# Four heads at a time through four PSUM banks in the second layer's attention, an eighth bank after the first layer, and new planner ranks

## The chip, the cores and the metric

The kernel runs on one core of a Trainium2 chip. The time is device microseconds (us) of one execution. Three runs of the kernel before gave 568.88 us as median (568.84 to 570.18). The execution that the profiler recorded took 571.18 us, of which 569.4 us lie between its first and its last instruction (the span). All rows below are of that execution.

The engines: PE (TensorE) multiplies matrices and writes only to PSUM, a memory of eight banks of 512 f32 columns in 128 partitions; DVE (VectorE) and ACT (ScalarE) read PSUM and compute; POOL (GpSimd) works on SBUF; SP issues the DMAs. "PEld" is PE's weight load. PE's clock has two levels here, 1.2 and 2.4 GHz; the profile gives the granted clock of a stretch as a share of the upper one.

## The reference

Two transformer blocks run one after the other over x (4 batches, 256 tokens, 128 channels) with a context (4 x 256 tokens, 96 channels). Each has self-attention, cross-attention to the context and a gated feed-forward, each behind a layer norm and with a residual:

```python
x = attn(ln1(x), ln1(x)) + x
x = attn(ln2(x), context) + x
a, gate = split(ln3(x) @ Wp + bp)
x = (a * gelu(gate)) @ W2 + b2 + x

# attn, 16 heads: softmax(q k^T / sqrt(dhead)) v, then the output projection
```

The first block ("first layer") has 16 heads of 64 channels; the second block ("second layer") has 16 heads of 8 channels, and its weights go through an 8-bit quantization first. All of it is f32; the kernel splits operands into a rounded part and a rest (hi and lo) and adds three products where it needs the precision.

## The kernel before

**Units.** One attention of one batch is a unit: units 0 to 3 are the first layer's self-attention of batches 0 to 3, units 4 to 7 its cross-attention, 8 to 11 and 12 to 15 the same of the second layer. Beside them are two feed-forwards per batch. Batches don't depend on each other; within a batch everything is a chain: self, cross, feed-forward, self, cross, feed-forward.

**The steps of a second-layer unit** (function `second_layer` of the planner, lines 144 to 189; the instructions are in the engines' loops further down). A norm (DVE, POOL, DVE), a transpose `hT` on PE (line 930), the projections `qk` and `v` on PE (lines 894 to 896), then by pairs of heads, eight pairs:

- `smax`, line 992: four matmuls on PE with 32 contraction rows each, two heads at a time, into two PSUM banks. DVE takes the negated maxima out of the two banks (line 809, tile negmax_l).
- `mT`, line 1002: the maxima of four pairs are transposed on PE and copied by ACT (tile max_rows_l).
- `st`, lines 1024 and 1028: two matmuls that put the negated maxima into the banks, and four that add the scores. ACT takes the exponentials out (line 702, tile p).
- `pv`, line 1059: products of the exponentials with v, two pairs at a time; then ACT `u`, transposes `uT` (line 1105), a normalization on DVE, `oT` (line 1112) and the output projection `wo` (line 1077).

A head has its 32 rows at partitions 0, 32, 64 or 96: a pair of heads takes two of PE's four row groups, either 0 and 32 or 64 and 96, by the parity of the pair. The first layer's heads are wider (64 rows, lines 982, 912, 916; products at line 1041; output projection at line 1069).

**Banks.** Banks 0 to 6 are handed out by the planner, in adjacent pairs (`b2`) or singly (`b1`). Bank 7 (`LB`) holds only the first layer's row sums (line 1050); after the last reciprocal of a first-layer unit (step `rcp` of unit 7, DVE) nothing uses it.

**What sets the order.** `make_plan` (lines 56 to 305) is a list scheduler in the kernel's own program, run when the kernel is built. Every step is a job with an engine, a cost, a rank, predecessors, and slots that it takes and frees. Whenever an engine is free, the ready job with the lowest rank whose slots are free comes next; on PE and ACT a job of another mode (full array, 64 rows, 32 rows, 32 columns; exp or gelu) gets an addition to its rank. Ranks are numbers at lines 33 to 38: a start for each unit (`AT`) and each feed-forward (`FF_AT`), and offsets of the steps within a unit. The result is a fixed order of instructions on each engine and a fixed bank for each step. On the chip each engine goes through its list in order and waits on semaphores; before PE writes a bank it waits until that bank's former holder has been read out (`claim`, called at line 925).

Of the kernel before, what the change touches and what calls it, by code (L numbers as in the profile page):

```python
# [20 lines left out]
PAIRS = H // 2  # L21
# [11 lines left out]
AT = [-3.9, 44.2, 71.6, 104.5, 138.7, 183.8, 207.4, 241.8] + [385.5, 399.3, 427.0, 449.5] + [422.1, 509.5, 419.3, 536.2]  # L33
FF_AT = [46.9, 256.1, 333.0, 290.1, 173.3, 272.2, 320.0, 328.5]
QK_AT, QK_GAP, V_AT, SM_AT, SM_GAP, MT_AT, WO_AT = -26.38, 6.26, -7.13, -19.18, 5.51, -11.43, 64.2
G1, ST1, SPARE = 3.28, 25.72, 3
LATENCY = {"PE": 0.22, "ACT": 0.12, "DVE": 0.12, "POOL": 0.15, "SP": 0.1}
SWITCH = {"PE": (0.2, 24.4), "ACT": (1.3, 7.3)}
# [17 lines left out]
def make_plan():  # L56
# [87 lines left out]
    def second_layer(u, at):  # L144
# [23 lines left out]
        for p in range(PAIRS):  # L168
            rank = at + ST1 + G1 * p
            job("PE", "st", u, p, 0.5, rank, [("ACT", ("mT", u, p // 4))] + ([("PE", ("st", u, p - 1))] if p else []), "row32",  # L170
                takes=[("b2", ("st", u, p)), ("p", ("st", u, p))], frees=[("qk", ("qk", u, 0))] if p == 7 else [])
            job("ACT", "st", u, p, 1.06, rank, [("PE", ("st", u, p))], "exp", frees=[("b2", ("st", u, p))])
# [72 lines left out]
    def choose(pool):  # L245
        some = vacant["bank"]
        if pool == "b2":
            return next(((k, k + 1) for k in some if k + 1 in some), None)
        if pool == "b1":
            lone = [k for k in some if k - 1 not in some and k + 1 not in some]  # L250
            return lone[-1:] or (some[-1:] if len(some) >= SPARE else None)
        return vacant[pool][:1] or None

    while True:
        for e in engines:
            if free_at[e] > now + 1e-9:
                continue
            best = None
            for key in ready[e]:
                j = jobs[key]  # L260
                if any(choose(pool) is None for pool, _ in j.takes):
                    continue
                score = j.rank + (SWITCH[e][1] if j.mode and mode[e] and j.mode != mode[e] else 0.0)
                if best is None or score < best[0]:
# [6 lines left out]
            for pool, owner in j.takes:  # L271
                real = "bank" if pool in ("b1", "b2") else pool
                slot[real, owner] = tuple(choose(pool))
                prior[real, owner] = []
                for k in slot[real, owner]:
# [4 lines left out]
            extra = SWITCH[e][0] if e in SWITCH and j.mode and j.mode != mode[e] else 0.0  # L280
            mode[e] = j.mode or mode[e]
            free_at[e] = now + extra + j.cost
            order[e].append(j.step)
            spans[key] = (now, free_at[e])
            events.append((free_at[e], count, "own", key))
            events.append((free_at[e] + LATENCY[e] + j.lands, count + 1, "others", key))
            count += 2
        if not events:
            break
        event = min(events)  # L290
        events.remove(event)
        now, _, kind, key = event
        for f in followers[key]:
            same = f[0] == key[0] and key[0] != "SP"
            if same == (kind == "own"):
                left[f].discard(key)
                if not left[f]:
                    ready[f[0]].append(f)
        if kind == "others":
            for pool, owner in jobs[key].frees:  # L300
                real = "bank" if pool in ("b1", "b2") else pool
                vacant[real] += slot[real, owner]
                vacant[real].sort()
    assert len(spans) == len(jobs), [key for key in jobs if key not in spans]
    return order, slot, prior, spans
# [8 lines left out]
def build(nc, x_in, ctx_in, w3_in, wo_in, wp_in, w2_in, l1_in, ff1_in, ff2_in, cols_in, rows_in, out):  # L314
    order, slot, prior, _ = make_plan()
# [9 lines left out]
    with ctx:  # L325
# [99 lines left out]
        def wait_drained(eng, *steps):  # L425

            name = steps[0][0]
            if name == "pv":
                steps = [("u", u, i if u < 8 else i // 2) for _, u, i in steps]
            eng.wait_ge(drained[name], max(nth[DRAINED_BY[name], s] for s in steps) + 1)  # L430
# [224 lines left out]
        def _(act):  # L655
            for s in order["ACT"]:
# [42 lines left out]
                elif name == "st":  # L699
                    k = at("p", s)  # L700
                    wait_made(act, s)
# [27 lines left out]
        def _(v):  # L729
# [13 lines left out]
            for s in order["DVE"]:  # L743
# [56 lines left out]
                elif name == "smax":  # L800
                    wait_made(v, s)
# [84 lines left out]
        def _(pe):  # L886
# [35 lines left out]
            for s in order["PE"]:  # L922
                name, u, i = s
                if ("bank", s) in slot:
                    claim(s)
# [59 lines left out]
                elif name == "smax":  # L985
                    k, c = at("qk", ("qk", u, 0)), i // 2
                    wait_drained(pe, ("qk", u, 0), ("qk", u, 1))
                    sides = sides_of(s)
                    for ic in range(2):
                        for side in range(2):  # L990
                            r = 32 * (2 * (i % 2) + side)
                            ins = pe.matmul(sides[side][:, ic * T:ic * T + T],  # L992
                                            QKh[r:r + 32, k, c // 2, c % 2, ic * D:ic * D + D],
                                            QKl[r:r + 32, k, c // 2, c % 2, :], start=True, stop=True, tile_position=(r, 0))
# [23 lines left out]
                elif name == "st":  # L1018
                    k, kc, c = at("qk", ("qk", u, 0)), at("ctx", ("qk", u, 0)), i // 2
                    wait_drained(pe, ("mT", u, i // 4))  # L1020
                    sides = sides_of(s)
                    heads = [slice(32 * (2 * (i % 2) + side), 32 * (2 * (i % 2) + side) + 32) for side in range(2)]
                    for side, r in enumerate(heads):
                        pe.matmul(sides[side], SEL[r, c % 2:c % 2 + 1].to_broadcast([32, D]), MX1[r, kc, i // 4, :].unsqueeze(1).to_broadcast([32, 2, T]),  # L1024
                                  start=True, stop=False, skip_group_check=True, tile_position=(r.start, 0))
                    for jc in range(2):
                        for side, r in enumerate(heads):
                            ins = pe.matmul(sides[side][:, jc * T:jc * T + T], QKl[r, k, c // 2, c % 2, jc * D:jc * D + D],  # L1028
                                            QKh[r, k, c // 2, c % 2, :], start=False, stop=True, skip_group_check=True,
                                            tile_position=(r.start, 0))  # L1030
# [118 lines left out]
```

## Time and profile before

| | |
|---|---|
| median of three runs | 568.88 us (568.84 to 570.18) |
| profiled execution | 571.18 us, span 569.4 us |
| PE busy | 495.4 us, 87% of the span |
| DVE busy | 324.4 us, 57% |
| ACT busy | 297.8 us, 52% |
| POOL busy | 244.8 us, 43% |
| PE's mean granted clock | 0.913 |

How to read it: PE is the busiest engine, but its busy time is an average over stages. It also counts time at the lower clock, and matmuls that run side by side in different row groups count once. The span can be cut at three instructions: 60 us, about where the start is over; 334.3 us, where the first layer's last products with v (line 1041, unit 7) begin; and 545.1 us, where the second layer's last products with v (line 1059, unit 15) begin.

### The profile page before, as it was taken

What the parts mean: (1) busy time and instruction counts of PE and PEld (TensorE: products, weight loads), DVE (VectorE), ACT (ScalarE), POOL (GpSimd) and SP (SyncE); (2) the same over time, 40 slices, a digit from 0 to 9 for tenths busy, and PEclk for the clock granted to TensorE, in tenths of its full rate; (3) what the DMA queues carried; (4) which work ended last, traced back from release to release, by engine and by line L of the source; (5) the groups of instructions that cost most, each with busy time, mean ns of one, the idle gap of its engine ahead of it and who ended that gap; (6) DMA issues with size and microseconds to landing.
All of it is one profiled execution on the core that took longest, in us unless ns stands there. A gap on an engine that the chain in (4) does not pass through costs nothing. (4 is left out here: it accounts for less than half of the span.)

```text
span 569.4 us, 12590 instructions
## 1 busy us (share of the span) xinstructions
PE 495.4 (87%) x5104; PEld 385.8 (68%) x5104; DVE 324.4 (57%) x485; ACT 297.8 (52%) x394; POOL 244.8 (43%) x315
## 2 busy tenths in 40 slices
PE   0884999999999697989999988899889899998884
PEld 0773866877878576768778868676566565686564
DVE  5789565555484463662664177814675754585532
ACT  3642545454664352545655644466277465736661
POOL 6346889636574699893374833201110101110010
PEclk9979899999999897988999998779598896988898
DMA  8500002012130120300201203000000000000000
GB/s 274 168 2 1 1 17 61 2 27 52 41 75 1 34 43 15 92 9 3 69 8 34 45 3 75 2 1 2 1 1 2 1 1 1 1 11 10 1 2 18
DMA packets 11944, 17.17 MB, mean 30 GB/s; under 512 B 880, under 2 KB 9936, under 8 KB 11888
## 3 DMA queue, kind: packets, MB, share of 16 engines
q1 hardware_dynamic: 11888, 16.37, 10.9%
q8 instruction: 42, 0.69, 0.5%
q14 instruction: 14, 0.11, 0.1%
HBM read 15.71 MB, written 0.66 MB: 29 GB/s over the span
## 5 line engine op out<-in xcount | busy, mean ns | idle before, releaser
L702 ACT ACTIVATE p<-banks 128x1024 f32<-128x1024 f32 x128 | 126.7, 1026 | 72.6 <-PE banks L916 35.9
L586 POOL TENSOR_TENSOR p_sum<-p 128x512 f32<-128x512 f32 x64 | 82.8, 1294 | 48.5 <-PE banks L1050 20.8
L809 DVE TENSOR_REDUCE negmax<-banks 128x4 f32<-128x1024 f32 x64 | 75.3, 1219 | 34.9 <-PE banks L982 34.9
L809 DVE TENSOR_REDUCE negmax_l<-banks 128x4 f32<-128x1024 f32 x64 | 75.5, 1218 | 12.2 <-PE banks L992 12.2
L597 POOL TENSOR_SCALAR var_eps<-bn_mv 128x2 f32<-128x2 f32 x24 | 6.2, 260 | 176.7 <-DVE bn_mv L775 176.1
L1041 PE MATMUL banks<-p,v 128*32 128x256 f32 x1024 | 61.9, 382 | 0.0
L894 PE MATMUL banks<-h_hi,wqkv_hi 128*128 128x256 f32 x176 | 55.6, 316 | 6.8 <-DVE h_lo L788 3.9
L708 ACT ACTIVATE u<-banks 128x512 f32<-128x512 f32 x48 | 28.6, 599 | 59.1 <-PE banks L1041 41.8
L794 DVE TENSOR_TENSOR qk_lo<-banks,qk_hi 128x1024 fp32r<-128x1024 f32 x32 | 39.0, 1221 | 30.0 <-ACT qk_hi L675 30.0
L895 PE MATMUL banks<-h_hi,wqkv_lo 128*128 128x256 f32 x176 | 52.5, 298 | 0.0
L896 PE MATMUL banks<-h_lo,wqkv_hi 128*128 128x256 f32 x176 | 52.3, 297 | 0.0
L675 ACT ACTIVATE qk_hi<-banks 128x1024 fp32r<-128x1024 f32 x32 | 32.8, 1025 | 31.5 <-PE banks L896 31.4
L592 POOL TENSOR_TENSOR u<-u,r 128x512 f32<-128x512 f32 x32 | 41.1, 1284 | 18.9 <-DMA r<-r_scratch 16.6
L894 PEld LDWEIGHTS banks<-h_hi,wqkv_hi 128*128 128x128 f32 x176 | 36.3, 206 | 12.6 <-issue 4.9
L1041 PEld LDWEIGHTS banks<-p,v 128*32 128x32 f32 x1024 | 30.0, 109 | 21.4 <-issue 1.5
L1059 PE MATMUL banks<-p,v_l 128*32 128x256 f32 x512 | 42.1, 464 | 1.0 <-ACT p L702 0.9
L992 PE MATMUL banks<-qk_lo,qk_hi 32*128 32x256 f32 x256 | 30.9, 353 | 10.8 <-DVE negmax_l L809 5.4
L1069 PE MATMUL banks<-wo,u 128*128 128x128 f32 x256 | 35.5, 305 | 3.6 <-POOL u L592 3.6
L1069 PEld LDWEIGHTS banks<-wo,u 128*128 128x128 f32 x256 | 34.3, 219 | 4.7 <-issue 4.2
L895 PEld LDWEIGHTS banks<-h_hi,wqkv_lo 128*128 128x128 f32 x176 | 36.6, 208 | 0.2
L896 PEld LDWEIGHTS banks<-h_lo,wqkv_hi 128*128 128x128 f32 x176 | 36.5, 207 | 0.0
L912 PE MATMUL banks<-max_rows,max_select 64*128 64x512 f32 x128 | 29.3, 449 | 7.8 <-DVE qk_lo L794 5.5
(169 smaller groups left out, 1059.2 us busy)
## 6 DMA issues: line engine op xcount, KB each, us to landing
r<-r_scratch SPq DMA_DIRECT2D x16, 512.0 KB, 6.5
wqkv_lo_raw<-in_wq SPq DMA_DIRECT2D x2, 512.0 KB, 7.2
wo<-in_wo SPq DMA_DIRECT2D x2, 512.0 KB, 8.1
wqkv_lo_raw<-in_wk SPq DMA_DIRECT2D x1, 512.0 KB, 5.1
wqkv_lo_raw<-in_wv SPq DMA_DIRECT2D x1, 512.0 KB, 5.9
wp_lo_raw<-in_wp SPq DMA_DIRECT2D x1, 512.0 KB, 13.4
r_scratch<-r_rows SPq DMA_DIRECT2D x32, 4.0 KB
wqkv_lo_raw<-in_ff_t SPq DMA_DIRECT2D x1, 512.0 KB, 3.4
```

The source lines that it names most:

```text
L586: g.tensor_tensor(PS[:, k, :, :], Pr[:, kp, :, 0:T], Pr[:, kp, :, T:2 * T], ALU.add).then_inc(ps_done, 1)
L592: g.tensor_tensor(U[:, k, :, :], U[:, k, :, :], R[:, 2 * i:2 * i + 2, :], ALU.mult).then_inc(norm_done, 1)
L675: act.activation(QKh[:, k, :, :, :].rearrange("p a b c -> p a (b c)"), pair_of(s), ACT.Copy).then_inc(qk_rounded, 1)
L702: act.activation(Pr[:, k, :, :], pair_of(s), ACT.Exp, scale=float(DH0 if u < 8 else DH1) ** -0.5).then_inc(drained["st"], 1)
L794: ins = v.tensor_tensor(lo, pair_of(s), hi.bitcast(F32), ALU.subtract)
L809: v.tensor_reduce(dst.rearrange("p i s -> p s i"), src, AX.X, ALU.max, negate=True).then_inc(drained["smax"], 1)
L894: pe.matmul(dst, w[0], m[0], start=True, stop=False, skip_group_check=True)
L895: pe.matmul(dst, w[1], m[0], start=False, stop=False, skip_group_check=True)
L896: return pe.matmul(dst, w[0], m[1], start=False, stop=True, skip_group_check=True)
L1041: ins = pe.matmul(bank[32 * c:32 * c + 32, kk * T:kk * T + T], V[:, i // 2, jc, col:col + 32], Pr[:, kp, c // 2, jc * T:jc * T + T], start ...
L1059: ins = pe.matmul(bank[32 * c:32 * c + 32, (i % 2) * T:(i % 2) * T + T], V1[:, kc, jc, 4 * i + c, :], Pr[:, at("p", ("st", u, 2 * i + c // ...
L1069: ins = pe.matmul(bank[:, t * D:t * D + D], U[:, at("u", ("pv", u, p // 2)), p % 2, t * D:t * D + D], Wo[:, p, :], start=(p == 0), stop=(p ...
```

## The change

**The products.** In the second layer `smax` and `st` become one job for four heads (two pairs) on PE. It claims the banks of both pairs, four in all, and issues the matmuls of the four heads head by head, so that the four row groups follow each other; one semaphore increment at the end serves both pairs. DVE's maxima and ACT's exponentials stay as they were, one instruction for each pair; the first of a chunk now also waits for the second pair's matmuls. The number of matmuls is unchanged.

**The bank.** When `rcp` of unit 7 is done, the planner adds bank 7 to the banks that it hands out. The first step that takes it waits for that reciprocal.

**The planner.** All ranks are new: the second layer's steps and the feed-forwards now have starts below most of the first layer's, so they go first as soon as they are ready. A single bank may be taken when two (before: three) are free. PE may be left idle for a short time rather than switch modes, if a job of the present mode with a lower rank is about to become ready. The planner's own reckoning of PE's time takes a clock into account. These only choose the order.

```diff
-AT = [-3.9, 44.2, 71.6, 104.5, 138.7, 183.8, 207.4, 241.8] + [385.5, 399.3, 427.0, 449.5] + [422.1, 509.5, 419.3, 536.2]
+AT = [-10.4, 32.5, 69.5, 113.0, 145.0, 175.6, 211.8, 236.9] + [-113.2, -68.7, -46.5, -37.5] + [-64.7, -20.6, -55.5, -45.8]
...
-G1, ST1, SPARE = 3.28, 25.72, 3
+G1, ST1, SPARE = 5.21, 24.55, 2
...
-        for p in range(PAIRS):
-            rank = at + 5 + G1 * p
-            job("PE", "smax", u, p, 0.26, rank, [("DVE", ("qk", u, 0)), ("DVE", ("qk", u, 1))], "row32",
-                takes=[("b2", ("smax", u, p))])
-            job("DVE", "smax", u, p, 1.22, rank, [("PE", ("smax", u, p))], frees=[("b2", ("smax", u, p))])
+        for c in range(4):
+            rank = at + 5 + 2 * G1 * c
+            job("PE", "smax", u, c, 0.28, rank, [("DVE", ("qk", u, 0)), ("DVE", ("qk", u, 1))], "row32",
+                takes=[("b2", ("smax", u, p)) for p in (2 * c, 2 * c + 1)])
+            for p in (2 * c, 2 * c + 1):
+                job("DVE", "smax", u, p, 1.22, rank + 0.1 * (p % 2), [("PE", ("smax", u, c))], frees=[("b2", ("smax", u, p))])
...
+    def released(key):
...
+        if key == ("DVE", ("rcp", 7, 0)):
+            yield "bank", NBANK
+            holder["bank", NBANK] = key[1]
...
+            if e == "PE" and PATIENCE and j.mode != mode[e] and mode[e] and j.rank > PATIENT and soon(e, now + PATIENCE, best[0]):
+                continue
...
-                if ("bank", s) in slot:
+                if name in ("smax", "st") and u >= 8:
+                    claim((name, u, 2 * i))
+                    claim((name, u, 2 * i + 1))
+                elif ("bank", s) in slot:
                     claim(s)
...
-                    sides = sides_of(s)
+                    sides = sides_of((name, u, 2 * i)) + sides_of((name, u, 2 * i + 1))
                     for ic in range(2):
-                        for side in range(2):
-                            r = 32 * (2 * (i % 2) + side)
...
+                        for head in range(4):
+                            r = 32 * head
+                            ins = pe.matmul(sides[head][:, ic * T:ic * T + T],
+                                            QKh[r:r + 32, k, i // 2, i % 2, ic * D:ic * D + D],
+                                            QKl[r:r + 32, k, i // 2, i % 2, :], start=True, stop=True, tile_position=(r, 0))
...
-                    for side, r in enumerate(heads):
-                        pe.matmul(sides[side], SEL[r, c % 2:c % 2 + 1].to_broadcast([32, D]), MX1[r, kc, i // 4, :].unsqueeze(1).to_broadcast([32, 2, T]),
+                    heads = [slice(32 * head, 32 * head + 32) for head in range(4)]
+                    for side, r in zip(sides, heads):
+                        pe.matmul(side, SEL[r, i % 2:i % 2 + 1].to_broadcast([32, D]), MX1[r, kc, i // 2, :].unsqueeze(1).to_broadcast([32, 2, T]),
                                   start=True, stop=False, skip_group_check=True, tile_position=(r.start, 0))
```

In the changed kernel the lines are others: maxima products 1052 (before 992), negated maxima 1084 (1024), scores 1088 (1028), second layer's products with v 1119 (1059), transposed maxima 1062 (1002), normed input 990 (930), first layer's output projection 1129 (1069), feed-forward's last product 1157 (1097).

What the change makes of the order on PE, around the first layer's last output projection (tiles wo and u). Before, the second layer's first unit is at its maxima (tile qk_lo) there, and its scores (max_rows_l, then qk_hi) begin just behind:

```order
L992 MATMUL banks<-qk_lo,qk_hi 128x256 x4
L1097 MATMUL banks<-w_0,g_t 128x128 x8
L992 MATMUL banks<-qk_lo,qk_hi 128x256 x16
L1069 MATMUL banks<-wo,u 128x128 x16
L992 MATMUL banks<-qk_lo,qk_hi 128x256 x4
L1024 MATMUL banks<-max_rows_l,max_select 128x512 x2
L1028 MATMUL banks<-qk_hi,qk_lo 128x256 x4
L992 MATMUL banks<-qk_lo,qk_hi 128x256 x8
L1024 MATMUL banks<-max_rows_l,max_select 128x512 x2
L1028 MATMUL banks<-qk_hi,qk_lo 128x256 x4
```

In the changed kernel the same place looks like this:

```order
L1119 MATMUL banks<-p,v_l 32x256 x8
L1084 MATMUL banks<-max_rows_l,max_select 128x512 x4
L1088 MATMUL banks<-qk_hi,qk_lo 128x256 x8
L990 MATMUL banks<-ident,xhat 128x128 x2
L1052 MATMUL banks<-qk_lo,qk_hi 128x256 x16
L1119 MATMUL banks<-p,v_l 32x256 x8
L1129 MATMUL banks<-wo,u 128x128 x16
L1062 MATMUL banks<-ident,negmax_l 98x128 x2
L1052 MATMUL banks<-qk_lo,qk_hi 128x256 x8
L1084 MATMUL banks<-max_rows_l,max_select 128x512 x4
L1088 MATMUL banks<-qk_hi,qk_lo 128x256 x8
```

Maxima come in groups of eight matmuls, scores in groups of four and eight. The second layer is much further on at this place: unit 8 is done, and unit 9 is at its products with v.

DVE at the start of the program, before: the first input's rest (h_lo), a statistic of the second layer's weights (quant_scalars), then the rests of the first projections (qk_lo) and the maxima (negmax). The split of the context (ctx_hi, ctx_lo, with the memsets ahead of it) comes only behind those maxima:

```order
L788 TENSOR_TENSOR h_lo<-h_lo_raw,h_hi 128x256
L772 BN_STATS bn_stats<-x 128x6
L773 BN_STATS bn_stats<-x 128x6
L774 BN_AGGR bn_mv<-bn_stats 128x2
L775 BN_AGGR bn_mv<-bn_stats 128x2
L858 TENSOR_REDUCE quant_scalars<-l1w 128x6 x2
L858 TENSOR_REDUCE quant_scalars<-l1w 96x2 x2
L859 COPY quant_scalars<-quant_scalars 128x1
L794 TENSOR_TENSOR qk_lo<-banks,qk_hi 128x1024 x3
L783 TENSOR_SCALAR xhat<-x,bn_mv,rstd 128x128 x2
L794 TENSOR_TENSOR qk_lo<-banks,qk_hi 128x1024
L809 TENSOR_REDUCE negmax<-banks 128x2x2 x8
```

In the changed kernel, from the second norm's statistics on:

```order
L831 BN_AGGR bn_mv<-bn_stats 128x2
L832 BN_AGGR bn_mv<-bn_stats 128x2
L806 MEMSET ctx_hi 32x1024
L806 MEMSET ctx_lo 32x1024
L808 MEMSET wqkv_hi 32x2048
L808 MEMSET wqkv_lo 32x2048
L809 MEMSET negmax_l 128x784
L810 CAST ctx_hi<-ctx_lo_raw 96x1024
L812 TENSOR_TENSOR ctx_lo<-ctx_lo_raw,ctx_hi 96x1024
L840 TENSOR_SCALAR xhat<-x,bn_mv,rstd 128x128 x2
L851 TENSOR_TENSOR qk_lo<-banks,qk_hi 128x1024
```

The context's split now stands ahead of the first qk_lo, whose banks PE needs for its next projections.

## Rows read from the trace of the kernel before

**Rows 1.** Windows: busy us of each engine, with instructions; granted clock, DMA.
```profile
0.00:60.00 60.00, 34.34 (x270) 28.27 (x272) 43.64 (x72) 26.13 (x30) 33.93 (x58) 0.90 0.33 105
60.00:334.30 274.30, 257.69 (x2988) 205.55 (x2986) 143.83 (x191) 140.52 (x180) 185.39 (x210) 0.97 0.14 33
334.30:545.10 210.80, 188.42 (x1743) 138.92 (x1743) 129.40 (x201) 124.00 (x171) 23.64 (x45) 0.85 0.03 8
545.10:569.40 24.30, 14.98 (x112) 13.09 (x112) 7.54 (x22) 7.17 (x15) 1.84 (x4) 0.93 0.03 11
```

**Rows 2.** Groups by line: count, busy us, mean ns, idle before and releasers.
```profile
L702 ACT ACTIVATE p<-banks 128x1024 f32<-128x1024 f32 x128 | 126.7, 1026 | 72.6 <-PE banks L916 35.9 <-PE banks L1028 35.1
L809 DVE TENSOR_REDUCE negmax_l<-banks 128x4 f32<-128x1024 f32 x64 | 75.5, 1218 | 12.2 <-PE banks L992 12.2
...
L1024 PE MATMUL banks<-max_rows_l,max_select 32*128 32x512 f32 x128 | 31.4, 555 | 4.3 <-DVE negmax_l L809 2.3 <-ACT p L702 2.0
L992 PE MATMUL banks<-qk_lo,qk_hi 32*128 32x256 f32 x256 | 30.9, 353 | 10.8 <-DVE negmax_l L809 5.4 <-ACT p L702 3.9 <-DVE qk_lo L798 1.1
```

**Rows 3.** Timeline of PE, scores of two pairs one behind the other: start, us.
```profile
386.81 0.49 PE L1024 MATMUL banks<-max_rows_l,max_select 32*128 32x512 f32 x2
...
387.38 0.39 PE L1024 MATMUL banks<-max_rows_l,max_select 32*128 32x512 f32 x2
...
387.93 0.44 PE L930 MATMUL banks<-ident,xhat 128*128 128x128 f32 x2
```

**Rows 4.** Timeline of PE, scores of two pairs side by side.
```profile
377.32 0.52 PE L1024 MATMUL banks<-max_rows_l,max_select 32*128 32x512 f32 x4
377.65 0.42 PE L1028 MATMUL banks<-qk_hi,qk_lo 32*128 32x256 f32 x8
```

**Rows 5.** Timeline of PE, maxima products of three pairs, then of one.
```profile
465.90 0.94 PE L992 MATMUL banks<-qk_lo,qk_hi 32*128 32x256 f32 x12
466.77 1.07 PE L1059 MATMUL banks<-p,v_l 128*32 128x256 f32 x16
467.77 0.50 PE L992 MATMUL banks<-qk_lo,qk_hi 32*128 32x256 f32 x4
```

**Rows 6.** Timeline of PE, a score pair at the lower clock.
```profile
472.29 0.79 PE L1024 MATMUL banks<-max_rows_l,max_select 32*128 32x512 f32 x2 [0.34 <-DVE negmax_l L809]
...
473.42 0.79 PE L1024 MATMUL banks<-max_rows_l,max_select 32*128 32x512 f32 x2
```

**Rows 7.** Timeline of PE, a gate projection at full clock.
```profile
375.76 0.28 PE L896 MATMUL banks<-h_lo,wp_hi 128*128 128x256 f32 x1
375.88 0.28 PE L894 MATMUL banks<-h_hi,wp_hi 128*128 128x256 f32 x1
```

**Rows 8.** Timeline of DVE: first and last instruction of the context's split.
```profile
40.51 0.91 DVE L749 MEMSET ctx_hi<- 32x1024 f32 x1 [0.27 <-issue]
...
48.73 2.19 DVE L755 TENSOR_TENSOR ctx_lo<-ctx_lo_raw,ctx_hi 96x1024 fp32r<-96x1024 f32 x1
```

**Rows 9.** Waits of PE: whom it waited for; us in total, times, longest.
```profile
PE banks L912 <- DVE qk_lo L794: 5.5, 1, 5.5
```

**Rows 10.** Timeline of PE: steps of batch 3's and batch 2's chains.
```profile
354.79 0.38 PE L1069 MATMUL banks<-wo,u 128*128 128x128 f32 x1
454.68 0.63 PE L930 MATMUL banks<-ident,xhat 128*128 128x128 f32 x2
498.96 0.58 PE L1077 MATMUL banks<-l1w 128*128 128x128 f32 x1
552.43 0.35 PE L1077 MATMUL banks<-l1w 128*128 128x128 f32 x1 [0.52 <-ACT l1w L720]
```

**Rows 11.** Windows as in rows 1, two stretches of the second layer.
```profile
360.00:380.00 20.00, 18.05 (x132) 12.99 (x132) 10.90 (x16) 12.66 (x18) 2.76 (x6) 0.66 0.00 1
...
400.00:420.00 20.00, 16.77 (x128) 12.63 (x121) 13.87 (x21) 8.49 (x13) 1.81 (x4) 0.68 0.00 1
```

More of the change, by code:

```diff
@@ L243, in make_plan, with choose @@
     events, count, now, spans = [], 0, 0.0, {}
[L245 to L252, printed above, removed]
+    def choose(takes, some):
+        got, left_of = [], {}
+        for pool, owner in takes:
+            real = "bank" if pool in ("b1", "b2") else pool
+            free = left_of.setdefault(real, list(some[real]))
+            if pool == "b2":
+                k = next((k for k in free if k + 1 in free), None)
+                new = None if k is None else [k, k + 1]
+            elif pool == "b1":
+                lone = [k for k in free if k - 1 not in free and k + 1 not in free]
+                new = lone[-1:] or (free[-1:] if len(free) >= SPARE else None)
+            else:
+                new = free[:1]
+            if not new:
+                return None
+            for k in new:
+                free.remove(k)
+            got.append((real, owner, new))
+        return got
@@ new lines, in released, with clocked @@
+    def released(key):
+        for pool, owner in jobs[key].frees:
+            real = "bank" if pool in ("b1", "b2") else pool
+            for k in slot[real, owner]:
+                yield real, k
+        if key == ("DVE", ("rcp", 7, 0)):
+            yield "bank", NBANK
+            holder["bank", NBANK] = key[1]
+    def clocked(start, cost):
+        t, work = start, cost
+        while work > 1e-9:
+            n = int(t / WINDOW + 1e-9)
+            while len(speed) <= n:
+                load = streamed[len(speed) - 1] / WINDOW
+                speed.append(1.0 if load > (0.85 if speed[-1] < 1 else 0.45) else 0.5)
+                streamed.append(0.0)
+            step = min(work / speed[n], (n + 1) * WINDOW - t)
+            streamed[n] += step
+            t, work = t + step, work - step * speed[n]
+        return t
@@ new lines, in soon @@
+    def soon(e, until, score):
+        some = {real: list(v) for real, v in vacant.items()}
+        over = set()
+        for t, _, kind, key in events:
+            if t <= until:
+                over.add((kind, key))
+                if kind == "others":
+                    for real, k in released(key):
+                        some[real].append(k)
+        for v in some.values():
+            v.sort()
+        for key, after in left.items():
+            j = jobs[key]
+            if key[0] == e and key not in spans and j.mode == mode[e] and j.rank < score:
+                if all(("own" if f[0] == e else "others", f) in over for f in after) and choose(j.takes, some):
+                    return True
+        return False
@@ L260, in make_plan @@
                 j = jobs[key]
-                if any(choose(pool) is None for pool, _ in j.takes):
-                    continue
                 score = j.rank + (SWITCH[e][1] if j.mode and mode[e] and j.mode != mode[e] else 0.0)
-                if best is None or score < best[0]:
+                if (best is None or score < best[0]) and choose(j.takes, vacant) is not None:
                     best = (score, key)
@@ L279, in make_plan @@
                     holder[real, k] = owner
[L280 removed]
+            cost = j.cost + (SWITCH[e][0] if e in SWITCH and j.mode and j.mode != mode[e] else 0.0)
             mode[e] = j.mode or mode[e]
[L282 removed]
+            free_at[e] = clocked(now, cost) if e == "PE" else now + cost
             order[e].append(j.step)
@@ L427, in wait_drained @@
             name = steps[0][0]
+            if name == "rcp":
+                eng.wait_ge(r_done, nth["DVE", steps[0]] + 1)
+                return
             if name == "pv":
```

58 lines of the change are left out of this document (28 added, 30 removed).

## The prediction

> **What bounds the kernel now.** I read four views: the busy times in stretches of the span, the groups by line, PE's timeline where the changed products stand, and its list of waits. In the stretches [rows 1], look at PE's busy time and its clock. From 60 to 334.3 us, the first layer's part, PE is busy 257.7 of 274.3 us at 0.97 of full clock: there it is the bound. From 334.3 to 545.1, nearly all second layer, it is busy 188.4 of 210.8 us but at a clock of 0.85, while DVE has 129.4 and ACT 124.0 us of work, about 60%. So PE bounds this stretch too, partly by slowness: 22.4 us idle, and its work would be 188.4 x 0.85 = 160 us at full clock. The last 24.3 us are the end of one batch's chain.
>
> In the groups [rows 2], the second layer's pair products wait little for banks: 4.3 us before the scores' first matmuls (line 1024) and 10.8 before the maxima's (992), 15.1 us in all, 0.12 us for each of 128 jobs. What these jobs cost is their own time.
>
> **Four heads at once.** Two score pairs one behind the other take 386.81 to 387.93, 1.12 us until the next work starts [rows 3]. Two pairs can already run side by side before the change: at 377.32 four line-1024 matmuls stand together, then eight of line 1028, and all is over at 377.65 + 0.42 = 378.07, after 0.75 us [rows 4]. The saving on a chunk of four heads is therefore at least 0.37 us; I take 0.40, since the next work could start before the last matmul ends. For the maxima, three pairs take 465.90 to 466.77, 0.87 us [rows 5]; the timeline's starts show the first two of them side by side, so a chunk costs what one pair does, about 0.43, and that is the saving. The other pair there, alone, lasts 0.50 against 0.94 for the three [rows 5].
>
> Of 32 chunks of scores six already run four abreast by chance, and six of the maxima; 26 are left of each. 26 x (0.40 + 0.43) = 21.6 us at full clock, and at the stretch's 0.85 it is 25.4 us. Bounds: 0, if PE would only wait instead, and 43 us, if all of it ran at the lower clock, where a score pair takes 472.29 to 473.42, 1.13 us, twice as long [rows 6].
>
> **What banks and waits add.** A chunk claims four banks, so PE waits for the later of two readers. Behind it in PE's queue stands everything, and DVE and ACT wait for that. At worst each of the 64 chunks waits for one more exponential (1.03 us) or reduction (1.22) [rows 2]: 64 x 1.1 = 70 us. At best the 15.1 us of waiting in [rows 2] goes. What speaks for the better side is the new order: around the first layer's last output projection, maxima, scores and products of two or three units alternate, so that PE has other work while a chunk's four banks are read, and from there on there are eight banks instead of seven. I take the value nearest to the row, a gain of 6 of the 15 us. DVE's second reduction of a chunk waits for nothing new.
>
> **What moves.** Ahead of the first layer's last products with v, the changed order has, beyond what stood there before: two projections (24 matmuls), two v products (12), gate and hidden projection of one feed-forward (24), at 0.12 us from start to start [rows 7], 7.2 us; five chunks of maxima at 0.44, 2.2 us; two of scores at 0.75, 1.5 us; two products with v at about 1.07 [rows 5], 2.1 us; and four small transposes, about 0.3 each by the start of one in [rows 3], 1.2 us. Together 14.2 us. At 0.97 clock that lengthens the first stretch by 14.6 us; at 0.85 it shortens the second by 16.7.
>
> **The start.** DVE splits the context from 40.51 to 48.73 + 2.19 = 50.92, 10.4 us [rows 8]. Before, PE's longest wait for DVE in mid-program came of it: 5.5 us for a qk_lo [rows 9]. The change puts the split, and the weights' statistic, ahead of the first qk_lo, while PE can fill only three bank pairs and then stops. The same 10.4 us of DVE stand in its queue either way, and DVE is the fullest engine there, 43.6 of 60 us [rows 1]: what the first maxima lose, the later ones win back. I cost it at nothing; bounds are a gain of 5.5 us and a loss of 10.4, if the cover (the later DVE work moving up) fails.
>
> **The sum.** Against the profiled execution's span: 569.4 + 14.6 - 16.7 - 25.4 - 6.0 = 535.9 us; the last 24.3 us have the same steps as before (products with v, feed-forward, output projection, feed-forward). The median of the runs, 568.88, lies 0.5 us below that span, so I predict 535.4, or 535.
>
> **A chain as a check.** What comes late next is the last batch's chain. Unit 7's output projection stands at 354.8 [rows 10]; 14.6 us later is 369.4. Before, batch 3's second-layer input came 33.1 us after it (387.93, [rows 3]). A second-layer unit took 44.3 us from its input to its output projection with another unit beside it (454.68 to 498.96), and from the last output projection to the end it was 569.4 - 552.4 = 17.0 us [rows 10]. 369.4 + 33.1 + 2 x 44.3 + about 5 for the norm between (an estimate, from the 33.1 us, which hold two norms and a feed-forward) + 17.0 = 513. The chain lies 22 us under the sum: PE's throughput still decides, and 513 is about the floor.
>
> **Rivals.**
> 1. *The order is better than the sum.* More waits and slow clock go than the 6 us; the end comes close to the chain: 513 to 520. For it: 22.4 idle us and the clock of 0.85 [rows 1]. Against: nothing shows which of them go.
> 2. *Part of the saving turns into waits.* Chunks wait for their four banks: with 0.2 to 0.5 us more on each of 64, 12 to 31 us come on, 547 to 566. For it: six or seven of eight banks were always in use by pairs. Against: bank 7, and other units in between.
> 3. *Reading the banks is the bound.* Every exponential and reduction stays (64 x 1.03 and 64 x 1.22 us in the second layer, [rows 2]); if these paced PE all through, the 31.4 us of the two gains would turn into waiting, and the 2.1 us by which the moved work gains with it: 568.9, no change. Against: DVE and ACT are at about 60% in this stretch [rows 1]. The Trainium skill says this of such a change (TensorEngine Tiling (Array Packing), PSUM Bottleneck): tiling speeds up TensorE but not the reading of PSUM, which may become the bottleneck. By that rule the time stays at about 568; the trace agrees for short stretches, as where a score pair follows every 1.13 us [rows 6], and not for the whole.
> 4. *Slower: the clock stays low.* With its products compressed, PE is idle more often between reads, and its clock falls as in the stretches of 0.66 and 0.68 around the end of the first layer [rows 11]. The second stretch holds 160 - 14.2 - 21.6 = 124 us of full-clock work; at 0.67 that is 185 us; behind the first stretch's 334.3 + 14.6 = 348.9, with the idle 22.4 and no gain of waits: 348.9 + 185 + 22.4 + 24.3 = 580.6, less 0.5, 580. It decides from a clock of 124 / (569.4 - 24.3 - 348.9 - 22.4) = 0.71 in that stretch downward. For it: in those two stretches PE counts as busy 18.05 and 16.77 of 20 us and yet has the low clock. Against: the mean of the whole stretch is 0.85, and the new order mixes in full-array work. The Trainium skill (TensorE: Matmul & The Clock Gate, Part 1) says that the throttled clock is the default and activity of the array releases it; by that rule fuller row groups in less time could cost clock, at most this 580, and the trace agrees that the first layer's dense part has 0.97 and the second layer's 0.85 [rows 1].
>
> That four row groups don't run together at all is excluded by [rows 4].
>
> **How the numbers follow.** Forecast, 520 to 547: 0.48. Rival 1: 0.14. Rival 2: 0.24. Rival 3: 0.05. Rival 4: 0.09. A measurement of this kernel can tell about 0.3%, 1.7 us, from no change. Rivals 1, 2 and the forecast are faster: 0.86; rival 3 is the same: 0.05; rival 4 slower: 0.09. For 8 in 10 I go from 512, the chain, to 562, which leaves out rivals 3 and 4, a little of rival 2 and what lies under the chain. The forecast's own range is 520 to 547.
>
> **What would show it.** The maxima's and scores' matmuls (now lines 1052, 1084, 1088) stand four abreast; their first matmuls' waits stay under 15 us. The last products of the first layer start near 349 us, the last of the second near 511. The clock of the stretch between stays above 0.8. Wrong would be: waits of tens of us before lines 1052 and 1084 (rivals 2, 3), a clock under 0.71 there (rival 4), or a first stretch that grows by far more than 15 us (the start, or work moved forward that PE can't hide).

## The result, and the profile after

The changed kernel takes 573.66 us (median of 4 runs, 572.29 to 574.31), the kernel before 569.21 beside it: ratio 1.0072, interval 1.0049 to 1.0096. It is slower by 0.7%; forecast were 535 us, range 512 to 562. The profiled span is 571.5 us (before 569.4), cut here at the same instructions as [rows 1]: 60 us, the start of unit 7's last products with v, the start of unit 15's.

Windows of the changed kernel, columns as in [rows 1]:
```profile
0.00:60.00 60.00, 25.27 (x162) 21.28 (x164) 45.83 (x74) 20.96 (x25) 29.77 (x56) 0.85 0.35 105
60.00:358.10 298.10, 278.58 (x3260) 221.01 (x3256) 163.27 (x205) 159.21 (x206) 189.65 (x212) 0.98 0.13 30
358.10:546.80 188.70, 150.01 (x1579) 105.08 (x1581) 113.85 (x185) 111.54 (x152) 23.48 (x44) 0.87 0.04 8
546.80:571.50 24.70, 15.51 (x113) 13.37 (x112) 7.43 (x22) 7.44 (x15) 1.83 (x4) 0.91 0.03 11
```
Three things stand against [rows 1]. In the first 60 us PE does 9 us less work (25.3 for 34.3), and unit 7's last products start at 358.1 where 349 was forecast. In the second stretch PE is busy 150.0 us, but idle 188.7 - 150.0 = 38.7 us, where it was 22.4 before. And the clock there is 0.87, not lower than before.

Groups of the product lines after (1052 was 992, 1084 was 1024, 1088 was 1028), and of the two readers:
```profile
L1084 PE MATMUL banks<-max_rows_l,max_select 32*128 32x512 f32 x128 | 18.3, 555 | 11.6 <-ACT p L759 5.5 <-DVE negmax_l L866 3.4 <-ACT max_rows_l L755 1.7
L1052 PE MATMUL banks<-qk_lo,qk_hi 32*128 32x256 f32 x256 | 17.7, 352 | 12.8 <-DVE negmax_l L866 6.9 <-ACT p L759 3.5 <-DVE qk_lo L855 1.2
L1088 PE MATMUL banks<-qk_hi,qk_lo 32*128 32x256 f32 x256 | 15.3, 308 | 0.0
...
L759 ACT ACTIVATE p<-banks 128x1024 f32<-128x1024 f32 x128 | 125.9, 1026 | 46.7 <-PE banks L973 31.8
L866 DVE TENSOR_REDUCE negmax_l<-banks 128x4 f32<-128x1024 f32 x64 | 74.9, 1217 | 30.1 <-PE banks L1052 29.9
```
Before, the three lines were busy 31.4 + 30.9 [rows 2] and 26.9 for line 1028, together 89.2 us; now 51.3. The merge does what it says: 38 us less in these lines. PE's whole busy time falls by 26 us (495.4 to 469.4); that is less, since a line's busy time also counts what runs beside other lines. But the waits ahead of the first matmuls rose from 4.3 + 10.8 [rows 2] to 11.6 + 12.8, from 15.1 to 24.4 us, and the span did not follow. In the second stretch PE waits 28.8 us for DVE's maxima (15.8) and ACT's exponentials (13.0), all its lines together, where it waited 17.0 (9.0 and 8.0) before: most of the rise of its idle time there, 22.4 to 38.7 us, is waiting for these two readers.

What a wait looks like after. Timelines of PE, then of DVE, three chunks of maxima of one unit in a row:
```profile
407.89 0.51 PE L1052 MATMUL banks<-qk_lo,qk_hi 32*128 32x256 f32 x8
409.78 0.51 PE L1052 MATMUL banks<-qk_lo,qk_hi 32*128 32x256 f32 x8 [1.38 <-DVE negmax_l L866]
412.04 0.80 PE L1052 MATMUL banks<-qk_lo,qk_hi 32*128 32x256 f32 x8 [1.75 <-DVE negmax_l L866]
```
```profile
408.45 4.62 DVE L866 TENSOR_REDUCE negmax_l<-banks 128x4 f32<-128x1024 f32 x4
```
A chunk needs PE for half a microsecond and DVE for two reductions, 4.62 / 2 = 2.31 us. Where PE's list holds nothing else between chunks, PE stands still at DVE's pace.

The start after. Timeline of ACT, POOL and DVE in turn:
```profile
13.89 0.56 ACT L728 ACTIVATE h_lo_raw<-banks,cols 128x256 f32<-128x256 f32 x1
23.64 1.06 ACT L721 ACTIVATE wp_hi<-wp_lo_raw 128x1024 fp32r<-128x1024 f32 x1 [9.20 <-DMA wp_lo_raw<-in_wp]
24.61 2.93 ACT L721 ACTIVATE wqkv_hi<-wqkv_lo_raw 128x1024 fp32r<-128x1024 f32 x3
27.45 2.82 ACT L732 ACTIVATE qk_hi<-banks 128x1024 fp32r<-128x1024 f32 x3
```
```profile
24.85 2.35 POOL L636 TENSOR_TENSOR wp_lo<-wp_lo_raw,wp_hi 128x1024 fp32r<-128x1024 f32 x1 [9.16 <-ACT wp_hi L721]
...
27.60 1.25 POOL L655 TENSOR_TENSOR rstd<-var_eps,mhalf 128x2 f32<-128x2 f32 x1
```
```profile
20.36 0.91 DVE L806 MEMSET ctx_hi<- 32x1024 f32 x1 [0.27 <-issue]
...
28.31 1.22 DVE L812 TENSOR_TENSOR ctx_lo<-ctx_lo_raw,ctx_hi 96x1024 fp32r<-96x1024 f32 x1
29.45 4.79 DVE L840 TENSOR_SCALAR xhat<-x,bn_mv,rstd 128x128 f32<-128x128 f32 x2
34.16 1.21 DVE L851 TENSOR_TENSOR qk_lo<-banks,qk_hi 128x1024 fp32r<-128x1024 f32 x1
```
Before, ACT came to the first qk_hi at 18.3 us (timeline of ACT, kernel before):
```profile
18.30 1.02 ACT L675 ACTIVATE qk_hi<-banks 128x1024 fp32r<-128x1024 f32 x1 [3.82 <-PE banks L896]
```
Now the feed-forward's weight `wp` stands in ACT's list ahead of unit 0's first qk_hi, and lands only at 23.6 us: ACT waits 9.2 us, and the first qk_hi comes at 27.5 us. On POOL the same weight stands ahead of the second batch's rstd, and on DVE the context split and that batch's xhat stand ahead of the first qk_lo, at 34.2 us. The new ranks moved more than the context split ahead, and the list of DVE alone did not show it.

### The profile page after: what moved, and what is told of

Read it like the earlier page. It is cut to its first block and busy times, and to the rows that moved or that the text cites. A ratio compares the mean times of both kernels' runs of the same rounds, so it can differ in the third digit from the quotient of the medians.

```text
span 571.5 us, 12592 instructions
## 1 busy us (share of the span) xinstructions
PE 469.4 (82%) x5104; PEld 360.7 (63%) x5104; DVE 330.4 (58%) x485; ACT 299.2 (52%) x396; POOL 244.7 (43%) x315
## 5 line engine op out<-in xcount | busy, mean ns | idle before, releaser
L759 ACT ACTIVATE p<-banks 128x1024 f32<-128x1024 f32 x128 | 125.9, 1026 | 46.7 <-PE banks L973 31.8
L866 DVE TENSOR_REDUCE negmax_l<-banks 128x4 f32<-128x1024 f32 x64 | 74.9, 1217 | 30.1 <-PE banks L1052 29.9
L765 ACT ACTIVATE u<-banks 128x512 f32<-128x512 f32 x48 | 28.7, 598 | 74.9 <-PE banks L1101 56.5
L951 PEld LDWEIGHTS banks<-h_hi,wqkv_hi 128*128 128x128 f32 x176 | 35.9, 204 | 15.8 <-issue 10.1
L878 DVE TENSOR_TENSOR x<-banks,x 128x256 f32<-128x256 f32 x24 | 10.1, 422 | 41.1 <-PE banks L1129 32.8
## 6 DMA issues: line engine op xcount, KB each, us to landing
wp_lo_raw<-in_wp SPq DMA_DIRECT2D x1, 512.0 KB, 15.7
```

What stands on the lines that cost most here:

```text
L759: act.activation(Pr[:, k, :, :], pair_of(s), ACT.Exp, scale=float(DH0 if u < 8 else DH1) ** -0.5).then_inc(drained["st"], 1)
L866: v.tensor_reduce(dst.rearrange("p i s -> p s i"), src, AX.X, ALU.max, negate=True).then_inc(drained["smax"], 1)
L951: pe.matmul(dst, w[0], m[0], start=True, stop=False, skip_group_check=True)
```

## The experiments

Each time is the median beside runs of the kernel before (569.77 us in the first four, 570.49 in the next three, 570.55 in the last three), with the ratio to it.

**1. Claims by pairs, in the changed order** (diff shortened). Each pair also signals its readers by itself.
```diff
-claim((name, u, 2 * i)); claim((name, u, 2 * i + 1))
-for the four heads: matmuls; ins.then_inc(made[name], 1)
+for half in range(2):
+    claim((name, u, 2 * i + half))
+    for its two heads: matmuls; ins.then_inc(made[name], 1)
```


> The changed kernel's order of work is kept; each chunk of four heads is issued as two pairs one behind the other, each pair claims its own two banks and tells its readers by itself. Theory A (claiming four banks at once is what ate the saving: after the change the two product lines wait 24.4 us for banks where they waited 15.1, with gaps of 1.66 to 2.0 us before a chunk of maxima): TensorE starts a pair as soon as two banks are free, the waits of the product lines fall below 15 us and the span falls by 8 to 20 us, to about 552 to 563. Theory B (the new order of the jobs, not the claim, is what costs): within 3 us of the changed kernel, 569 to 574. Theory C (four heads side by side in one go is worth the 0.40 and 0.43 us a chunk that the trace of the changed kernel seems to show, and two pairs in a row do not run side by side): TensorE's busy time rises by up to 64 x 0.4 = 26 us and the span by 10 us or more, to above 580.

568.44 us, ratio 0.9977 (0.9951 to 1.0003); span 566.8, 4.7 under the changed kernel's. Groups:
```profile
L1093 PE MATMUL banks<-max_rows_l,max_select 32*128 32x512 f32 x128 | 22.4, 525 | 5.9 <-DVE negmax_l L872 2.6 <-ACT p L765 2.0 <-ACT max_rows_l L761 1.2
L1059 PE MATMUL banks<-qk_lo,qk_hi 32*128 32x256 f32 x256 | 20.4, 339 | 10.4 <-DVE negmax_l L872 7.2 <-ACT p L765 2.3 <-DVE qk_lo L861 0.8
L1097 PE MATMUL banks<-qk_hi,qk_lo 32*128 32x256 f32 x256 | 19.4, 299 | 0.0
```
The waits fall from 24.4 to 16.3 us, near the 15.1 of before; the lines' busy time is 62.2 us, only 10.9 more, so theory C falls: two pairs in a row mostly do run side by side. Theory A holds in kind, but it is worth 5 us, not 8 to 20: most of the loss lies elsewhere. The edit changes claim, signal and order of issue together, so the 5 us belong to all three.

**2. The old order with pairs put together.** In the kernel before, PE's list has 25 more chunks with both pairs next to each other; each is still a job of its own.

> The kernel before, with its order of work; only in TensorE's list 25 of the 40 chunks whose two pairs stood apart have them next to each other (24 had them so already, 15 would lock up and stay apart). Banks, claims and the other engines' orders as before. Theory A (the merge itself saves TensorE time, and the loss of the change comes from its order and four-bank claim): TensorE busy falls by up to 25 x 0.4 = 10 us, and the span by 3 to 10 us, to 559 to 566. Theory B (pairs that stand together only wait for each other's banks; the reading of the banks by VectorE and ScalarE is the bound): the span stays within 2 us of 569.

575.96 us, ratio 1.0104 (1.0072 to 1.0135): slower, which neither theory expected. Groups:
```profile
L1064 PE MATMUL banks<-max_rows_l,max_select 32*128 32x512 f32 x128 | 30.3, 563 | 7.6 <-ACT p L742 3.5 <-DVE negmax_l L849 3.2 <-DVE g_t L870 0.7
L1032 PE MATMUL banks<-qk_lo,qk_hi 32*128 32x256 f32 x256 | 29.5, 356 | 10.7 <-DVE negmax_l L849 7.1 <-ACT p L742 1.9 <-DVE qk_lo L838 1.1
L1068 PE MATMUL banks<-qk_hi,qk_lo 32*128 32x256 f32 x256 | 25.3, 311 | 0.0
```
The lines' busy time fell by 4.1 us only (89.2 to 85.1), and their waits rose by 3.2. The span of 574.4 us is 5.0 longer: the first layer's part is 1.2 us shorter, the second stretch 4.7 longer (PE idle 25.9 us for 22.4, busy 189.6 for 188.4), the tail 1.5 longer. Standing next to each other in the list is not enough. A likely reason, not shown by itself, is that the second pair waits for its banks and the work that used to fill that wait now stands behind it.

**3. The context split back, alone.**
```diff
+dve = order["DVE"]   # then everything is planned again in this fixed order
+move csplit behind unit 0's smax 7; qstat 0 behind stat 1
```


> The changed kernel with one thing put back: on VectorE the context split stands behind unit 0's last row maxima, and the statistics of the first quantized weights behind the second batch's, as in the kernel before; all else in its place. Theory A (the startup, which the forecast costed at nothing, is worth some 9 us, and this is carried to the end): TensorE's busy time in the first 60 us rises from 25 to about 34 us, unit 7's last value product starts at about 349 in place of 358, and the span falls by 6 to 10 us, to 561 to 565. Theory B (the loss is given back later, since the second layer waits for banks and readers and not for TensorE): unit 7's last product is earlier by 5 us or more, but the span changes by less than 3 us.

580.64 us, ratio 1.0191 (1.0165 to 1.0218); span 578.2, 6.7 us above the changed kernel's. Timeline of DVE:
```profile
26.56 4.82 DVE L847 TENSOR_SCALAR xhat<-x,bn_mv,rstd 128x128 f32<-128x128 f32 x2 [7.12 <-issue]
31.30 1.21 DVE L858 TENSOR_TENSOR qk_lo<-banks,qk_hi 128x1024 fp32r<-128x1024 f32 x1
...
54.97 0.91 DVE L813 MEMSET ctx_hi<- 32x1024 f32 x1 [0.27 <-issue]
```
Both theories fall. DVE now stands idle 7.1 us ahead of the second batch's xhat, until POOL, which has the weight in front, is through with the rstd; the first qk_lo moves from 34.2 to 31.3 only, and 1.8 of these 2.9 us come from the weight, which ACT had at 21.8 us in this execution and at 23.6 in the other. The split then sits at 55 us, ahead of unit 1's qk_lo; that this place is what costs is argued, not tested by itself. Unit 0's last products came 6.0 us later, unit 7's 7.3, the last feed-forward's 5.5: a shift at the start goes through to the end almost whole.

**4. Without the eighth bank.** The order stays; the 51 jobs on bank 7 get others.

> The changed kernel's order of work, without the eighth bank (it stays with the row sums' place, unused after unit 7): 51 of the jobs get another bank. Theory A (free banks are what the second stretch waits for): the waits of the product lines grow from 24 us to 45 or more and the span grows by 20 to 45 us, to 590 to 617. Theory B (the chain of dependent steps or the readers' busy time is the bound, banks hardly matter): the span grows by less than 6 us.

620.05 us, ratio 1.0886 (1.0853 to 1.0919). Groups:
```profile
L1087 PE MATMUL banks<-max_rows_l,max_select 32*128 32x512 f32 x128 | 20.9, 635 | 32.7 <-DVE negmax_l L869 15.8 <-ACT p L762 13.5 <-DVE qk_lo L858 3.0
L1055 PE MATMUL banks<-qk_lo,qk_hi 32*128 32x256 f32 x256 | 20.1, 393 | 28.4 <-DVE negmax_l L869 15.0 <-ACT p L762 11.4 <-ACT max_rows_l L758 0.7
```
Theory A, at the edge of its range: waits of 61.1 us in place of 24.4, and 46 us of span. The second stretch, cut near its ends as above:
```profile
358.10:594.00 235.90, 166.84 (x1562) 117.99 (x1558) 113.09 (x184) 112.15 (x151) 23.45 (x44) 0.74 0.03 7
```
PE is idle 69 us there instead of 38.7, and its remaining work takes 17 us more, at a clock of 0.74 instead of 0.87: with the idle time the clock fell too, as rival 4 had it, though not in the changed kernel. In this order, with claims by four, free banks are what the second stretch hangs on.

**5. to 7. The start repaired, and both together** (diff shortened). In each, the moved steps stand later and all else keeps the changed order:
```diff
+ACT:  whi of wp behind qk of unit 2; whi of the second attention's weights behind it
+POOL: the same weights' wlo, and two additions xb, behind ps of units 1 and 2
+DVE:  csplit behind qk 2 of unit 1, qstat 0 and qscal 0 later     (not in 5)
+the claims by pairs of experiment 1                               (7 alone)
```


> The changed kernel; only the rounding of the second attention's weights and of the first feed-forward's (ScalarE's four casts, which now stand ahead of unit 0's queries and keys and wait 9.2 us for the last of these weights to land at 23.6 us, and GpSimd's four differences, which stand ahead of the second batch's normalization) goes behind unit 2, as far as the normalization's additions that hang on GpSimd's order with them. The context split on VectorE stays where the change put it. Theory A (two things in a row hold the startup, each alone as long as the other: taking one away gives nothing): unit 0's last value product, at 85.5 us after the change, moves by less than 3 us, the span by less than 3 us. Theory B (the late weights alone are the 9 us): it starts 8 us or more earlier, and the span falls by as much, to 563 or less.

> The kernel of the late weight splits, and on VectorE the context split behind unit 1's third pair of queries and keys, the statistics of the quantized weights and their scales some steps later too. From unit 2 on all engines keep the changed kernel's order; the products come four heads at a time, with eight banks. Theory A (the startup is worth 9 to 13 us, and what is lost or won there is carried to the end one for one, as the 6.0 us lost with the context split alone were, of which 5.5 were left at the end): unit 0's last value product at 70 to 76 in place of 85.5, unit 7's at 344 to 350 in place of 358.1, the span at 558 to 563, some 2% below the changed kernel and faster than the kernel before. Theory B (a kernel that is ahead runs into low clocks and banks that are not free): less than 4 us of it are left at the end, 567 or more.

> The repaired startup together with each pair of heads claiming its own banks. If the two gains come from different stretches and add up (startup 9 to 13 us, claims 4.7 us in the second stretch): the span at 553 to 559, about 3% below the changed kernel. If the one eats the other (the claims only won back what the late start had made tight): no faster than the repaired startup alone by more than 1 us.

Weights alone: 566.23 us, ratio 0.9934 (0.9909 to 0.9959). Weights and DVE's steps: 560.24, 0.9828 (0.9788 to 0.9867). With claims by pairs too: 555.12, 0.9729 (0.9699 to 0.9759). Windows of the second of these:
```profile
0.00:60.00 60.00, 39.20 (x352) 32.17 (x353) 44.38 (x78) 27.02 (x32) 30.60 (x64) 0.91 0.34 106
60.00:344.20 284.20, 263.07 (x3072) 207.93 (x3073) 158.53 (x201) 152.94 (x198) 189.56 (x204) 0.99 0.14 32
344.20:532.60 188.40, 147.87 (x1575) 104.74 (x1574) 113.88 (x185) 111.68 (x152) 23.47 (x44) 0.88 0.04 8
532.60:557.40 24.80, 15.69 (x113) 13.32 (x112) 7.45 (x22) 7.43 (x15) 1.84 (x4) 0.91 0.03 11
```
PE works 39.2 us of the first 60 where it did 25.3; unit 7's last products start at 344.2 instead of 358.1, 13.9 us earlier; the second stretch is as long as before the repair (188.4 and 188.7), and the span is 14.1 shorter. The late weights were worth 7.9 us of span by themselves (theory A of that run falls, theory B is met but for 0.6 us of span: unit 0's last products start 8.4 us earlier, the span is 563.6), the DVE steps 6.2 more once the weights were out of the way. Experiment 3 lost by a like move while the weights stood, but it put the split at another place, so the two don't compare one for one. Claims by pairs take another 5.5 us off, about what they took in the late kernel: the gains add up (spans of 557.4 and 551.9, 0.6 and 1.1 us under the ranges expected).

**8. to 10. Another order.** The planner got a cost of 10.4 for the context split and later landings of the weights, no clock, and ranks found by many trials against it (diff shortened):
```diff
-AT = [-10.4, 32.5, ...]   # and the other ranks
+AT = [-545.2, 46.2, 74.6, 104.6, ...]
-("w", 6, 0.5, 6.0)   job("DVE", "csplit", 0, 0, 2.4, ...)
+("w", 6, 0.5, 14.0)  job("DVE", "csplit", 0, 0, 10.4, ...)
```


> Products four heads at a time with a claim of all four banks and the eighth bank, as in the changed kernel; but the planner is given durations and landings nearer to the trace (10.4 us for the context split, later landings of the weights), no clock, and another set of ranks, found by trying many against the planner. By its own reckoning the order of the repaired startup ends at 559 (measured span 557.4) and this one at 538. Theory A (the order of the jobs is what the second stretch lost by, not the issuing by four): span 534 to 545, and from unit 7's last value product to the last one of all 165 to 175 us where the changed kernel took 188.7. Theory B (issuing by four is itself the bound, since its readers must empty four banks first): that stretch stays at 183 us or more and the span at 550 or more.

> The same order as the new order with four heads, each pair claiming its own two banks and telling its readers by itself. Theory A (the claim costs the same whatever the order): 4 to 6 us below that kernel, 529 to 541. Theory B (the loss by claims was one of the changed kernel's order, with pairs that came one behind another where nothing else was ready): within 2 us of it.

> The control for the merge: second-layer products in pairs as in the kernel before, each pair a job of its own; the eighth bank joins late as in the changed kernel, and the ranks were found by as many trials with the same planner. Its reckoning ends at 538 as that of four heads does. Theory A (issuing by four saves TensorE time that counts): the product lines' busy time is 80 us or more where four heads need 51, and the span is 10 us or more above the new order with four heads, 545 to 560. Theory B (bank and order decide, TensorE's time in the second stretch is cover): within 4 us of it.

Four heads: 553.33 us, ratio 0.9715 (0.9671 to 0.9759). The same with claims by pairs: 549.56, 0.9653 (0.9606 to 0.9699), the fastest kernel here. Pairs as jobs of their own: 558.86, 0.9792 (0.9749 to 0.9835). The second stretch of the first (its starts of units 7's and 15's last products), and the groups of the first and the third:
```profile
362.50:525.60 163.10, 133.16 (x1466) 95.84 (x1462) 104.69 (x167) 102.43 (x141) 22.16 (x41) 0.88 0.04 9
```
```profile
L1084 PE MATMUL banks<-max_rows_l,max_select 32*128 32x512 f32 x128 | 18.2, 554 | 10.7 <-DVE negmax_l L866 4.0 <-ACT p L759 2.0 <-DVE g_t L887 1.9
L1052 PE MATMUL banks<-qk_lo,qk_hi 32*128 32x256 f32 x256 | 17.4, 347 | 6.8 <-ACT p L759 3.3 <-DVE negmax_l L866 2.2 <-DVE x L878 0.9
L1088 PE MATMUL banks<-qk_hi,qk_lo 32*128 32x256 f32 x256 | 15.2, 307 | 0.0
```
```profile
L1078 PE MATMUL banks<-max_rows_l,max_select 32*128 32x512 f32 x128 | 28.8, 537 | 8.2 <-DVE negmax_l L863 3.0 <-ACT p L756 2.5 <-ACT max_rows_l L752 1.1
L1046 PE MATMUL banks<-qk_lo,qk_hi 32*128 32x256 f32 x256 | 25.8, 350 | 4.5 <-DVE negmax_l L863 1.8 <-ACT h_lo_raw L725 1.2 <-ACT p L756 0.6
L1082 PE MATMUL banks<-qk_hi,qk_lo 32*128 32x256 f32 x256 | 25.0, 304 | 0.0
```
The second stretch is 163.1 us with the merged products, 25.6 less than in the changed kernel: 16.9 us because less PE work is left for it (133.2 for 150.0; more of it stands in the first stretch, which ends at 362.5 us), 8.7 because PE is idle 29.9 us instead of 38.7. The two effects of the ranks were not taken apart. The stretch is theory A's, and a little shorter than its 165 to 175 us, but the span (551.4) missed A's 534 to 545; it is one that theory B allowed (550 or more), whose stretch of 183 us did not come. A likely reason is that this order's start is slow too (unit 0's last products at 80.8 us, 69.4 in the repaired one). The control bears on the merge: its lines are busy 79.6 us where four heads need 50.8, 28.8 us less; PE's whole busy time is 482.5 against 466.8 us, 15.7 less; and the span is 6.2 us shorter with four heads (the intervals of the two ratios still overlap). That lies between the two theories of this run (10 us or more, or under 4). The two kernels have ranks of their own, so the 6.2 us are not the merge's alone. Claims by pairs gave 3.9 us of span here, just under theory A's 4 to 6, with intervals that overlap.

## Why the prediction was wrong

The sum was 535.9; the span is 571.5, 35.6 more. By stretches: the first is 9.2 us longer than the sum had it (358.1 against 348.9), the second 26.0 (188.7 against 210.8 - 16.7 - 25.4 - 6.0 = 162.7), the tail 0.4. By the prediction's own terms:

- **The start, costed at nothing: failed, and the largest single cause that was shown.** PE is idle 54.2 us before unit 7's last products, where it was 42.3 before: 11.9 us for a term of 0. The cover named, later DVE work moving up, was not the one that counted: ACT and POOL stood behind a weight that lands at 23.6 us, DVE behind the context split and then the second batch's xhat, and PE behind them. What is lost there is not won back, because PE is the bound from 60 us on (278.6 of 298.1 us busy) and works its list in order. The repair gave 14.1 us and kept all 14.1 to the end. The bound of 10.4 covered only the step I saw moved, not what stood in ACT's and POOL's lists.
- **The bank waits, a gain of 6: failed with the wrong sign.** They grew by 9.3 us; PE's idle time in the second stretch came to 38.7 us where the sum had 22.4 - 6 = 16.4, a miss of 22.3 us. This is rival 2's mechanism (whose 64 x 0.2 to 0.5 us make 12.8 to 32, not 12 to 31). Claiming by pairs takes back 8.1 us of waiting and 4.7 us of span; what the rest hangs on is open.
- **The merge, 25.4: right in size for PE, wrong in what it is worth.** PE's whole busy time fell by 26 us, and its work in the second stretch was 150.0 us, against 162.7 - 16.4 = 146.3 in the sum. But the sum took PE's busy time for the bound to the end, and it was not: while PE's work there fell by 38.4 us (188.4 to 150.0), its idle time rose by 16.3. Experiments 8 and 10 point the same way: 15.7 us of PE's busy time between them, 6.2 us of span. This conversion is the other failed step.
- **The moved work, 14.6 and -16.7:** not tested by itself. The 164 matmuls listed did move (3254 to 3418 ahead of unit 7's last products), and PE's busy time ahead of it rose by 11.8 us, from 292.0 to 303.9, for the 14.6.
- **The clock:** 0.87, no lower than before; rival 4's mechanism did not act here, though its sign was the one that came.
- **The tail:** 24.7 us, forecast 24.3.
- **Rival 3** (reading the banks as the bound) is right locally, as at 407.9 us, and its time (568.9) came nearest. As the reason for the whole it is wrong: DVE and ACT have 113.9 and 111.5 us of work in 188.7, and with the same readers PE was idle 8.7 us less in experiment 8's order. The rule of the Trainium skill (TensorEngine Tiling (Array Packing), PSUM Bottleneck), that tiling leaves the reading of PSUM as it was and this may become the bottleneck, fits in part: the product lines lost 38 us, the readers' 125.9 and 74.9 us of work stayed, and the waits for them in the second stretch rose by 11.8 us.

Start and claims together took 19.6 us off the span (571.5 to 551.9, experiment 7). The 16.0 us that are left to the sum lie in the second stretch, 182.5 us there against 162.7, while the first is 3.9 us under the sum. Experiment 8 had that stretch at 163.1, with less work in it; why the new ranks leave PE idle there, and which of them, is open.

## What to carry to other kernels

When a change brings a new order, read all engines' lists at the start, and look for a step that waits for a late transfer ahead of the first work: in a kernel bound by one engine from then on, that loss went to the end whole here (14.1 us). Work saved on an engine counts only where nothing but that engine ends the wait; where a chunk's readers take longer than the chunk (2.3 us against 0.5 here), what matters is what else stands between chunks. And merging issue need not mean merging claims: claim and signal by the smaller unit, and the overlap mostly stays.

## What was not expected of the hardware

Pairs issued one behind the other, with claims in between, still overlap so far that the product lines are busy 62.2 us where the single issue has 51.3 and the separate jobs of the kernel before had 89.2.

DVE's two xhat instructions above took 4.79 us, 2.4 each, while POOL worked on two weights (timeline of POOL, then all xhat instructions of the changed kernel with the shortest, the median and the longest in ns):
```profile
28.93 5.23 POOL L636 TENSOR_TENSOR wqkv_lo<-wqkv_lo_raw,wqkv_hi 128x1024 fp32r<-128x1024 f32 x2
```
```profile
L840 DVE TENSOR_SCALAR xhat<-x,bn_mv,rstd x48: 333/342/2491, 12.0 to 557.9; 128x128 f32<-128x128 f32 x48
```
The long ones end with POOL's: of the ten xhat that took more than 0.45 us, nine end 0.08 us behind the end of a POOL instruction, and none of the other 38 lies within one. So such an instruction seems to stand until POOL's, here 2.3 and 2.8 us long, is over. The Trainium skill (SBUF — State Buffer, SBUF: two separate sides) has this as a lock on a port pair that DVE and POOL share, held for a whole instruction; it says so of POOL and of some kinds of DVE instruction only, and no run here shows whether xhat is of these kinds. The trace agrees with such a lock, and 2.49 against 0.34 us is the most it cost here. So the weights on POOL held the start in a second way, which no run took apart from the first.
